# Four stacked graph layers: the final result is normalised by ScalarE and GpSimd in place of VectorE, and the last layer's diagonal, Q parts and x parts come in another order

### Which function is being tuned?

```python
x, adj: (16, 1024, 256), (16, 1024, 1024), float32
# layer 0: masked attention of 8 heads, adj as bias and mask
scores = jnp.einsum('bhid,bhjd->bhij', q, k) / math.sqrt(HD) + edge_bias
attn = jax.nn.softmax(jnp.where(adj_mask[:, None], scores, -jnp.inf), axis=-1)
out = jnp.einsum('bhij,bhjd->bhid', attn, v)  # then reshaped, @ W_o.T
# layer 1: softplus(xn @ W_self + (I - D_out^-1/2 adj D_in^-1/2) xn @ W_neigh)
# layer 2: x + relu((adj @ h) @ W_rel + b_rel + h @ W_root), h = layer_norm(x)
# layer 3:
aggregated = jnp.einsum('bnm,bmd->bnd', adj, x)
h = (1.0 + eps) * x + aggregated
h = jax.nn.relu(h @ W1 + b1)
return h @ W2 + b2
# around each layer
x = _layernorm(x + layer(x), axis=-1)
```

### What was edited?

In the last layer of a graph:
- VectorE no longer normalises the result's first half (row tiles 0 to 3); ScalarE does it, after its splits of the hidden layer. For this GpSimd takes the shift (minus mean times root) of both halves. VectorE takes the statistics of all tiles before it goes on to the next graph.
- The second half (tiles 4 to 7) is normalised by GpSimd inside the next graph's attention, after the copy of row 5, and no longer by ScalarE. In the last graph ScalarE takes tiles 4 and 5 and VectorE 6 and 7.
- ScalarE rounds x for tiles 0 to 3 first, then the first part of Q, the diagonal, Q parts 1 and 2, x for tiles 4 to 7, and the last Q part. VectorE takes the low parts of x for tiles 0 to 3 before it normalises the second half of layer 2, and those of tiles 4 to 7 between the Q parts.
- The counters of finished result tiles and of shifts are kept by half.

```diff
--- before.py
+++ after.py
@@ -336,8 +336,8 @@
         u_dve = tally("u_dve", KT * NH // 2)
         u_lo = tally("u_lo", KT * NH)
         y3_ps = tally("y3_ps", NP)
-        y_done = tally("y_done", NT)
-        y_shift = tally("y_shift", 2)
+        y_done = [tally(f"y_done{i}", TPH) for i in range(NH)]
+        y_shift = [tally(f"y_shift{i}", 2) for i in range(NH)]
 
         def diagonal(t, half):
 
@@ -408,7 +408,7 @@
                             .then_inc(q_stacked[pair % 2].sem, 16)
 
             def store(b, half):
-                sp.wait_ge(y_done.sem, y_done.at(b, TPH * (half + 1)))
+                sp.wait_ge(y_done[half].sem, y_done[half].at(b, TPH))
                 sp.dma_start(out_t[b][:, half * TPH:(half + 1) * TPH, :], y_out[half]).then_inc(out_stored.sem, 16)
 
             def batch(b, v, has_next):
@@ -560,14 +560,21 @@
                 nc.gpsimd.tensor_tensor(adj_sided[t % 2][:, N:2 * N], adj_n[v][:, t, :], adj_sided[t % 2][:, N:2 * N],
                                         ALU.add).then_inc(sided.sem, 1)
 
-            def norm_shift3(b):
-                ts = slice(TPH, 2 * TPH)
-                pool.wait_ge(rstd_done[3][0].sem, rstd_done[3][0].at(b, 2))
+            def norm_shift3(b, half):
+                ts = slice(half * TPH, (half + 1) * TPH)
+                pool.wait_ge(rstd_done[3][0].sem, rstd_done[3][0].at(b, half + 1))
                 nc.gpsimd.tensor_tensor(mean_root[:, 0, ts], mv[:, ts, 0], rstd[:, 0, ts], ALU.mult)\
-                    .then_inc(y_shift.sem, 1)
-                pool.wait_ge(y_shift.sem, y_shift.at(b, 1))
+                    .then_inc(y_shift[half].sem, 1)
+                pool.wait_ge(y_shift[half].sem, y_shift[half].at(b, 1))
                 nc.gpsimd.tensor_scalar(neg_mean[:, 0, ts], mean_root[:, 0, ts], -1.0, 0.0, ALU.mult, ALU.add)\
-                    .then_inc(y_shift.sem, 1)
+                    .then_inc(y_shift[half].sem, 1)
+
+            def normalise_y(b):
+
+                pool.wait_ge(y_shift[1].sem, y_shift[1].at(b, 2))
+                for t in range(TPH, NT):
+                    nc.gpsimd.tensor_scalar(y_out[1][:, t - TPH, :], res[:, t, :], rstd[:, 0, t:t + 1],
+                                            neg_mean[:, 0, t:t + 1], ALU.mult, ALU.add).then_inc(y_done[1].sem, 1)
 
             def copy_row(b, n):
                 t, h = n // H, n % H
@@ -592,6 +599,8 @@
                         pool.wait_ge(sided.sem, sided.at(b, 3 * t + 3))
                     if not by_dma(n) and n >= EARLY_ROWS:
                         copy_row(b, n)
+                    if n == 5 and b > 0:
+                        normalise_y(b - 1)
                     for step, turn in zip((no_edge, below, above), (1, 3, 5) if t else (5, 7, 7)):
                         if h == turn and t + 1 < NT:
                             step(b, v, t + 1)
@@ -643,12 +652,13 @@
                     for step in (no_edge, below, above):
                         step(b + 1, 1 - v, 0)
                 norm_root(b, 3, 0, 0)
+                norm_shift3(b, 0)
                 if has_next:
                     pool.wait_ge(sided.sem, sided.at(b + 1, 3))
                     for n in range(EARLY_ROWS):
                         copy_row(b + 1, n)
                 norm_root(b, 3, 1, 0)
-                norm_shift3(b)
+                norm_shift3(b, 1)
 
             for step in (no_edge, below, above):
                 step(0, 0, 0)
@@ -671,9 +681,9 @@
                 nc.scalar.activation(xT[:, 0, half * HALF:(half + 1) * HALF], bank[2 - 2 * half], ACT.Copy)\
                     .then_inc(xT_act.sem, 1)
 
-            def project(b, first, hi):
-
-                for k in range(4):
+            def project(b, first, hi, ks=range(4)):
+
+                for k in ks:
                     act.wait_ge(qk_ps.sem, qk_ps.at(b, first + k + 1))
                     scaled = q_scale[:, k // 2:k // 2 + 1] if first == 0 else 1.0
                     nc.scalar.activation(hi[:, k // 2, (k % 2) * HALF:(k % 2 + 1) * HALF], bank[first + k], ACT.Copy,
@@ -683,15 +693,13 @@
                 act.wait_ge(v_ps.sem, v_ps.at(b, k + 1))
                 nc.scalar.activation(rows(v_sb, k), bank_pair(4 + k), ACT.Copy).then_inc(v_act.sem, 1)
 
-            def normalise_y(b):
-
-                act.wait_ge(y_shift.sem, y_shift.at(b, 2))
-                act.wait_ge(summed[3].sem, summed[3].at(b, NP))
-                if b > 0:
-                    act.wait_ge(out_stored.sem, out_stored.at(b, 0))
-                for t in range(TPH, NT):
-                    nc.scalar.activation(y_out[1][:, t - TPH, :], res[:, t, :], ACT.Identity, scale=rstd[:, 0, t:t + 1],
-                                         bias=neg_mean[:, 0, t:t + 1]).then_inc(y_done.sem, 1)
+            def normalise_y(b, ts):
+                half = ts[0] // TPH
+                act.wait_ge(y_shift[half].sem, y_shift[half].at(b, 2))
+                act.wait_ge(out_stored.sem, out_stored.at(b, 0))
+                for t in ts:
+                    nc.scalar.activation(y_out[half][:, t % TPH, :], res[:, t, :], ACT.Identity, scale=rstd[:, 0, t:t + 1],
+                                         bias=neg_mean[:, 0, t:t + 1]).then_inc(y_done[half].sem, 1)
 
             def batch(b, v, has_next):
 
@@ -716,10 +724,9 @@
                             .then_inc(probs.sem, 1)
                     if n == LAG:
                         project_v(b, 2)
-                        if b > 0:
-                            normalise_y(b - 1)
                     if n == LAG + 1 and b > 0:
-                        act.wait_ge(y_done.sem, y_done.at(b - 1, NT))
+
+                        act.wait_ge(y_done[1].sem, y_done[1].at(b - 1, TPH))
                     if LAG <= n < UNITS + LAG:
                         u = n - LAG
                         if u >= PT_SLOTS:
@@ -803,17 +810,25 @@
                         act.wait_ge(z2_ps.sem, z2_ps.at(b, i + 1))
                         nc.scalar.activation(rows(z_hi, i), bank_pair(i), ACT.Copy).then_inc(z_hi_done[1].sem, 1)
 
+                def z3_high(i):
+                    act.wait_ge(x3_done.sem, x3_done.at(b, 2 * i + 2))
+                    nc.scalar.activation(rows(z_hi, i), rows(cur, i), ACT.Copy).then_inc(z_hi_done[2].sem, 1)
+
+                act.wait_ge(conv_ps.sem, conv_ps.at(b, NP))
+                z3_high(0)
+                z3_high(1)
                 if has_next:
-                    project(b + 1, 0, q_hi[1 - v])
-                act.wait_ge(conv_ps.sem, conv_ps.at(b, NP))
+                    project(b + 1, 0, q_hi[1 - v], (0,))
                 for half in range(NH):
                     act.wait_ge(diag_eps_sum.sem, diag_eps_sum.at(b, half + 1))
                     nc.scalar.activation(diagonal(adjT_hi[v], half), diag_full[:, half, :, :], ACT.Copy)\
                         .then_inc(diag_hi.sem, 1)
-                for i in range(NP):
-                    act.wait_ge(x3_done.sem, x3_done.at(b, 2 * i + 2))
-                    nc.scalar.activation(rows(z_hi, i), rows(cur, i), ACT.Copy).then_inc(z_hi_done[2].sem, 1)
                 if has_next:
+                    project(b + 1, 0, q_hi[1 - v], (1, 2))
+                z3_high(2)
+                z3_high(3)
+                if has_next:
+                    project(b + 1, 0, q_hi[1 - v], (3,))
                     project(b + 1, 4, k_hi[1 - v])
                 for k in range(CT * NH):
                     act.wait_ge(h_ps.sem, h_ps.at(b, k + 1))
@@ -827,8 +842,10 @@
                     if k % 2 == 0:
                         nc.scalar.activation(u_raw[:, k % KT, cols], bank[4 + k % 4][:, :], ACT.Relu,
                                              bias=b1[:, k % KT:k % KT + 1]).then_inc(u_act.sem, 1)
+
+                normalise_y(b, (0, 1, 2, 3))
                 if not has_next:
-                    normalise_y(b)
+                    normalise_y(b, (4, 5))
 
             for half in range(NH):
                 transpose_x(0, half)
@@ -881,9 +898,9 @@
                 nc.vector.tensor_copy(xT[:, 1, half * HALF:(half + 1) * HALF], bank[3 - 2 * half])\
                     .then_inc(xT_dve.sem, 1)
 
-            def project(b, first, hi, lo):
-
-                for k in range(4):
+            def project(b, first, hi, lo, ks=range(4)):
+
+                for k in ks:
 
                     dve.wait_ge(qk_hi.sem, qk_hi.at(b, first + k + 1))
                     cols = slice((k % 2) * HALF, (k % 2 + 1) * HALF)
@@ -925,13 +942,11 @@
                         add_max(n)
                     if n == NP - 2:
                         add_max(NP - 1)
-                    if n == 0 and b > 0:
-                        row_moments(b - 1, 3, 1)
                     if n in (1, LAG + 1):
                         project_v(b, 1 if n == 1 else 3)
-                    if n == LAG + 1 and b > 0:
-
-                        dve.wait_ge(y_done.sem, y_done.at(b - 1, NT))
+                    if n in (LAG, LAG + 1) and b > 0:
+
```

(28 more changed lines are left out.)

### What did one profiled run look like?

The page is one execution under the profiler, slowest core; times in us unless marked ns, Lnnn a source line. Parts: engine busy times, 40 slices in busy tenths (PEclk is TensorE's granted clock), DMA queues, the critical chain, the costliest instruction groups (busy, mean ns, idle before and its releaser), DMA issues.

```text
span 4764.3 us, 109273 instructions
## 1 busy us (share of the span) xinstructions
PE 4624.6 (97%) x43520; PEld 3795.0 (80%) x43520; DVE 3390.3 (71%) x6643; ACT 2837.9 (60%) x5859; POOL 2588.4 (54%) x2474
## 2 busy tenths in 40 slices
PE   7999999999999999999999999999999999999998
PEld 5888788787887878878888778887788877878777
DVE  6759577595875948669496684966849678595774
ACT  6739367393763837648375482854828458294572
POOL 6538274472844728447284472935628356383652
PEclk9999999999999999999999999999999999999999
DMA  5132041320413204132130321303213031220410
GB/s 159 53 89 86 10 138 46 93 81 11 141 41 98 77 23 134 37 103 80 33 120 32 110 74 43 114 28 113 70 48 109 28 118 66 59 103 23 123 52 9
DMA packets 199979, 354.44 MB, mean 74 GB/s; under 512 B 26416, under 2 KB 127536, under 8 KB 199472
## 3 DMA queue, kind: packets, MB, share of 16 engines
q1 hardware_dynamic: 199472, 347.45, 23.1%
HBM read 104.08 MB, written 16.78 MB: 25 GB/s over the span
## 4 chain that ended last, share of the span: by engine, by line
PE 82%; DVE 7%; issue 3%; POOL 3%; ACT 3%; SPq 1%; DMA 0%; DVEq 0%; ACTq 0%; POOLq 0%
PE psum L1256 20%; PE psum L1233 11%; PE psum L1201 10%; PE psum L1138 9%; PE psum L1140 9%; PE psum L1139 9%; PE psum L1302 4%; PE psum L1158 2%; PE psum L1165 2%; PE psum L1318 2%; POOL rstd L502 2%; PE psum L1146 1%; PE psum L1335 1%; PE psum L1241 1%; PE psum L1267 1%
## 5 line engine op out<-in xcount | busy, mean ns | idle before, releaser
L919 DVE CUSTOM_DVE_ANT_0 row<-psum,row,we_neg 128x1024 f32<-128x1024 f32 x1024 | 1304.4, 1274 | 50.6 <-POOL row L581 28.6
L714 ACT ACTIVATE row<-row,neg_max 128x1024 f32<-128x1024 f32 x1024 | 1173.8, 1146 | 63.2 <-DVE neg_max L919 63.2
L1256 PE MATMUL psum<-ident,row 128*128 128x128 f32 x8192 | 1092.3, 277 | 18.1 <-ACT row L714 17.7
L1256 PEld LDWEIGHTS psum<-ident,row 128*128 128x128 f32 x8192 | 911.4, 141 | 207.9 <-issue 95.2
L581 POOL COPY row<-adj_sided 128x1024 f32 x784 | 799.5, 1046 | 151.5 <-PE psum L1256 143.5
L942 DVE COPY pT<-psum 128x512 f32<-128x512 f32 x1024 | 703.1, 687 | 115.3 <-PE psum L1256 114.4
L1201 PE MATMUL psum<-ks,qs 96*128 96x512 f32 x2048 | 734.6, 440 | 44.6 <-DVE res L1100 24.5
L499 POOL TENSOR_SCALAR var_e<-mv 128x4 f32<-128x4 f32 x192 | 38.8, 202 | 1204.9 <-DVE mv L902 1198.2
L730 ACT ACTIVATE pT<-psum 128x512 f32<-128x512 f32 x1024 | 600.3, 586 | 105.0 <-PE psum L1256 103.6
L1138 PE MATMUL psum<-z_lo,adjT_hi 128*128 128x256 f32 x2048 | 601.3, 294 | 0.0
L1139 PE MATMUL psum<-z_hi,adjT_hi 128*128 128x256 f32 x2048 | 579.3, 283 | 0.0
(11 more groups left out here) (141 smaller groups left out, 8204.6 us busy)
## 6 DMA issues: line engine op xcount, KB each, us to landing
row<-adj_sided SPq DMA_DIRECT2D x240, 512.0 KB, 3.0
adj_n<-in_adj_dram SPq DMA_DIRECT2D x64, 1024.0 KB, 6.9
x<-in_x_dram SPq DMA_DIRECT2D x32, 1024.0 KB, 6.1
ks<-k_hi SPq DMA_DIRECT2D x256, 128.0 KB, 3.0
qs<-q_hi SPq DMA_DIRECT2D x512, 64.0 KB, 2.5
ks<-k_lo SPq DMA_DIRECT2D x128, 128.0 KB, 2.8
qs<-q_lo SPq DMA_DIRECT2D x256, 64.0 KB, 2.0
out_dram<-y_out SPq DMA_DIRECT2D x32, 512.0 KB, 3.2
```

Of the source, the lines that this page charges most:

```text
L714: nc.scalar.activation(row[:, u % ROW_SLOTS, :], row[:, u % ROW_SLOTS, :], ACT.Exp, scale=-1.0, bias=neg_max[:, u:u + 1], accum_out=row_su ...
L919: nc.vector.tensor_tensor_reduce(row[:, n % ROW_SLOTS, :], score_pair(n), row[:, n % ROW_SLOTS, :], we_neg[:, n % H:n % H + 1], 3e38, ALU. ...
L1256: last = nc.tensor.transpose(pT_bank(k)[:, i * P:(i + 1) * P], row[:, u % ROW_SLOTS, j * P:(j + 1) * P], ident)
```

### How fast was the old version?

| | |
|---|---|
| time, median of 3 | 4761.41 us (4760.82 to 4762.05) |
| profiled execution, its own time | 4766.09 us |
| its span | 4764.3 us |
| mean granted TensorE clock | 0.995 of full speed |
| TensorE busy | 4624.6 us, 97% |
| VectorE busy | 3390.3 us, 71% |
| ScalarE busy | 2837.9 us, 60% |
| GpSimd busy | 2588.4 us, 54% |
| DMA queue of the transfers | 347.45 MB, 23.1% of 16 engines' span |
| share of TensorE in the chain that ended last | 82% |
| of VectorE, GpSimd, ScalarE in it | 7%, 3%, 3% |

### Did it help?

New time over old: 0.9884, so faster.

| | |
|---|---|
| before, in the runs beside it | 4761.73 us (4760.82 to 4762.77) |
| changed | 4706.21 us (4704.86 to 4708.84) |
| ratio | 0.9884, 95% interval 0.9871 to 0.9896 |
| span, before and changed | 4764.3 and 4705.6 us |

What follows compares the result with a forecast made beforehand. TensorE, busy 97% of the span, was taken to bound the kernel, so only its waits could be won. Terms of -24.5, -15, about -1.3 and -1.4 us were summed to -42 us, giving 4719 us, range 4708 to 4736.

Steps and rivals of the forecast that it cites:

- both mechanisms: TensorE's waits for VectorE's residual sums (24.5 us) and for the low parts of x (24.2 us) were forecast to shrink.
- The failed step: Before a batch's second score: with normalising on ScalarE, TensorE's wait for the residual sums goes, -24.5 us in 14 pauses.
- Layer 3's part: Last layer's aggregation: low parts of x done before TensorE's projections end, -15 us, and about -1.3 us in the last batch.
- GpSimd's new tiles: Attention loop: four tiles, about 3.7 us, should just fit before the next edge mask; at most a few tenths per batch exposed.
- The rival of a slower kernel: GpSimd's 3.7 us isn't hidden and delays the loop's rows 15 times: +55 us against -42, 4774 us; slower given 0.03.
- The tail: End of the kernel: the last output, four tiles in 2.06 us on one engine, is shared by two, -1.4 us.

### Why the time fell, and where the prediction was right or wrong

The changed kernel took 4706.2 us against 4761.7 us; forecast were 4719 us, a gain of 42 us, in a range from 4708 us. Direction and both mechanisms were right, the size of one term was too small, and the time lies 2 us outside the range.

**The main cause of the gain is the end of TensorE's pause before the second score of each graph.** In the kernel before, VectorE put the normalisation of the result's first half between the second and the third residual sum: it stood idle for 1.44 us until GpSimd had the roots, then worked 3.52 us, and only then did the sums that free the score's PSUM banks. With the normalisation moved and layer 3 left in its old order the kernel took 4725.4 us, 35.9 us less than before. With only TensorE's pause put back into the changed kernel, by a wait for another result, it took 4742.3 us (4733.9 to 4746.8), 36.1 us more than the changed kernel.

**The failed step: the pause was sized by its waits, 24.5 us.** The prediction held that on an engine busy 97% of the span only the waits can be won; it put at nothing what TensorE's own work behind a pause takes longer. Laid over each other, the traces of the kernel before and the changed one differ by 36.9 us in this stretch, and the move of the normalisation alone gave 35.9 us. (The trace of the kernel before is of an execution 4.4 us slower than the median, so the two traces lie 58.7 us apart over all, the medians 55.5 us.) Of the 12.4 us that were missed, 8.3 us are half clock: behind five of the fifteen pauses the granted clock was at its lower level of 1.2 GHz for 3.41 us (0.51 in the stretch measured), and each such graph change took 1.65 us longer, from its first to its ninth score matmul, than one with an equal pause at full clock (14.40 against 12.75 us). Another 3.7 us are 15 times the 0.25 us by which a pause cost more than its length (12.75 us with 2.0 us of waiting, 10.49 us with none). By the Trainium skill's "TensorE: Matmul & The Clock Gate", section Terms, the penalty is about the throttled time times one minus the granted ratio; 3.41 us at one half gives 1.7 us, and the 1.65 us measured here agree. A trace row of the second score, read before the prediction, showed 1.19 us for two matmuls that take 0.73 us at most other graph changes; to read that duration, and not only the wait ahead of it, was the way to see it. That row was a lucky one: of the five graph changes with half clock only two show it there (1.19 and 0.95 us), since at the others the clock fell later.

**Layer 3's part was forecast at 15 us plus 1.3 us in the last graph, and gave 18.5 plus about 1.7 us.** The order works as described: half of the low parts of x goes into VectorE's wait for the roots, and the last of them ends at 1743.8 us, ahead of the end of the projections at about 1747.1 us in the changed trace. Each wait of 1.0 us was worth 1.24 us, the same quarter of a microsecond more than its length. In the last graph the wait itself shrank by only 0.54 us (9.16 to 8.62 us), less than forecast; the rest of the 1.7 us is the clock, which behind this wait stood at 1.2 GHz for 5.8 us before and for 3.4 us in the changed kernel. That length also differed between kernels with the same order in layer 3, so this rest is not shown to be the change's. With layer 3 reordered alone the kernel took 4745.5 us, 15.8 us less than before; its pauses before the second score stayed, with half clock behind six of them in place of five.

**GpSimd's new tiles were thought to fit before the next edge mask, at a few tenths of a microsecond per graph.** They nearly do: they end at 1801.30 us and the mask starts at 1801.39 us, in ten of the fifteen graphs 0.4 us later than with these tiles on ScalarE. They take 2.19 us, not the 3.7 us taken from a mask operation with as many elements. Put back on ScalarE in the attention, with all else as changed, the kernel took 4703.2 us; the changed one's time is 4706.2 us, of another occasion, and the traces differ by 4.1 us in the attention. The rival of a slower kernel, with GpSimd's work exposed at 3.7 us per graph, thus falls: about 0.3 us per graph is exposed on average, as forecast.

**The tail, the last output shared by two engines, was forecast at 1.4 us and gave 1.7 us.** That is what the traces differ by from TensorE's last matmul to the end; with layer 3 reordered and the normalisation as before they differ by 0.0 us there.

**What was not needed.** It was taken for granted that the normalisation has to leave VectorE. With one line moved in the kernel before, so that VectorE normalises after its four sums, it took 4728.7 us, 35.3 us less than the kernel before beside it: nearly all that the whole move of the normalisation gave. Right behind the roots it stood in TensorE's way for 1.44 + 3.52 us; behind the sums, with GpSimd's row copies no longer beside it, it took 1.37 us, and there was room for it: TensorE's third score came about 0.1 us later. That line moved together with layer 3's new order was not run.

### What carries over to other kernels?

Where an engine frees a buffer that TensorE waits for, put the work that frees it first and what only needs its result after it; try this before giving the work to another engine. Size a pause of TensorE by laying its instructions over those of a change without a pause, not by the wait alone: the granted clock and the durations behind the pause belong to its cost. And when a price is read from a row, ask what runs beside it: the same four tiles on VectorE took 3.52 us in one place and 1.37 us in another.

### What did the runs show of the hardware that was not expected?

- Pauses of 1.77 to 2.0 us were followed by half clock for 3.41 us in five of the fifteen graph changes of the kernel before, in six with layer 3 reordered, and in ten with the pause put back. None was behind shorter ones, nor behind those of 1.0 us before layer 3. Pauses of the same length were also followed by full clock, and which graph is hit changes from kernel to kernel; no run here settles what decides.
- Four tiles of normalisation on VectorE took 3.52 us while GpSimd copied rows during 3.05 us of it, in all fifteen graph changes, and 1.37 us behind the sums, where the copies overlap them by only 0.07 us. In the kernel before itself the first three tiles took 1.1 us each and the fourth, behind the copies, 0.40 us; in the last graph, with GpSimd idle, all four took 1.38 us. The Trainium skill's "SBUF — State Buffer", section Who interferes with whom, says that a two-port VectorE instruction and GpSimd exclude each other for a whole instruction; these numbers agree with it, but no run varied the copies alone.
